# Attention GRU: the score copies and the row selector move from VectorE to ScalarE

## The chip, the cores and the metric

One Trainium2 chip, one core. The metric is device microseconds (us) of one execution of the program. All data is fp32; the matrix products of the recurrence are split in high and low parts (fp32r). Engines are named as in the profile: PE (TensorE), DVE (VectorE), ACT (ScalarE), POOL (GpSimd), SP (the queue that issues DMAs).

## The reference

```
aw  = einsum('bti,hi->bth', targets, W_w) + W_b
att = softmax(sum(aw * history, -1), axis=1)       # over t
xu, xr, xg = history @ {xu,xr,xg}_w.T + bias
for t in range(200):
    u = sigmoid(xu_t + h @ hu_w.T + hu_b) * att_t
    r = sigmoid(xr_t + h @ hr_w.T + hr_b)
    g = tanh(xg_t + r * (h @ hg_w.T + hg_b))
    h = (1 - u) * h + u * g
out = concat([h, targets[:, 0]]) @ ln2_w.T + ln2_b
```

B = 1024 sequences, T = 200 steps, 128 inputs, 128 hidden units.

## The kernel before

The 1024 sequences are two groups of 512 (N). The attention comes first, then the recurrence.

**Attention.** A unit is one step t of one group: four products of 128 sequences, each 128 x 129 (`unit_a` on PE, line 411, into a ring of four PSUM banks with the names h_ps, h_ps, u_ps, xg_ps), and four fused multiply-and-sum instructions on DVE (`unit_a`, line 778), each of which leaves 128 dot products in one column of `s_dots`. PE is at most two units ahead of DVE: half h of unit j waits until DVE has done half h of unit j-2 (semaphore `a_dots`, which counts halves, plus 4 from two memsets). 20 units are one turn of a loop (BODY = 20, j = 0 to 19). Ten turns are group 0 (turn 0 is written out on some engines), ten are group 1. The inputs come in chunks of 5 units, 2.56 MB each, into four buffers (`pair_buf`), reloaded by SP when `a_dots` says that a buffer's units are done. `s_dots` has two halves of 10 units; `keep_dots` (line 787) copies a full half (128 x 4 x 10) to its place in `scores`: at j = 1 the second half of the turn before, at j = 11 the first half of this turn. The softmax of group 0 runs in the first turn of group 1.

**Early rows.** In the turns of group 1 the first ten recurrence steps of group 0 (LEAD = 10, called early attention rows here) run between the units, one in a turn. In turn i PE does, ahead of unit j: the history part of the update gate (j = 2, `update_of_history`, lines 446 to 448), of the reset gate (j = 5), the state's part of the reset gate (j = 8, lines 452 to 456), of the update gate (j = 10), the attention row (j = 12, `att_row`: the row times `sel`, lines 441, 442), the state's part of the candidate (j = 13), and the candidate's history part (j = 16). `sel` is column i of the identity spread over 128 columns (`select`, line 850 on DVE, at j = 3 of turn i). ACT splits the history of turn i in `split_pre` (`x_hi`, line 636), POOL makes `x_lo` of it (`split_low`, line 310), and PE's work at j = 2 waits for `x_lo` (`xl_done`). POOL then makes the new state in three instructions (lines 320, 323, 325), ACT rounds it (`pre_round`, line 640), POOL makes `h_lo` (line 330), and PE waits for that at j = 8.

**Recurrence.** After the attention a loop of slots, each a step of one group, ends the program.

Every engine works strictly in the order of its program, which is written out by hand. Semaphore waits stand in it where they are written.

Of the kernel before, what the change touches and what calls it, by code (L numbers as in the profile page):

```python
# [6 lines left out]
ACT = mybir.ActivationFunctionType  # L7
AX = mybir.AxisListType
ENGINE = mybir.EngineType
# [3 lines left out]
P = 128  # L13
# [4 lines left out]
def bass_attention_gru(nc, pair, targ0, w_att_in, w_all, out):  # L18
    G, CH, H, _, _, N = pair.shape
    T = CH * TC  # L20
    KB = N // P
    BUFS = 4
    BODY = BUFS * TC
    A_ITERS = T // BODY
    UNITS = G * T
    SLOTS = 2 * G * TC
    HALF = BODY // 2
# [4 lines left out]
    V_BANKS = 4  # L32
# [16 lines left out]
    with ExitStack() as ctx:  # L49
        def sb(name, shape, dt=F32):  # L50
            return ctx.enter_context(nc.sbuf_tensor(name, shape, dt))

        def sem(name):
            return ctx.enter_context(nc.semaphore(name))
# [16 lines left out]
        ident = sb("ident", [P, P])  # L71
# [9 lines left out]
        sel = sb("sel", [P, P], F32R)  # L81
# [3 lines left out]
        s_dots = [sb(f"s_dots{i}", [P, KB, HALF]) for i in range(2)]  # L85
        scores = sb("scores", [P, KB, G * T])
# [36 lines left out]
        ident_ready = sem("ident_ready")  # L123
# [9 lines left out]
        a_dots = sem("a_dots")  # L133
        a_sum = sem("a_sum")
# [12 lines left out]
        sel_ready = sem("sel_ready")  # L147
        row_mm = sem("row_mm")
# [464 lines left out]
        def _(act):  # L613
            nc.scalar.preload_act_table(ACT.Exp)

            def split_early(s, x):
                nc.scalar.activation(x_hi[s][:, :], x, ACT.Copy).then_inc(early_hi, 1)

            def softmax_exp(g):
                act.wait_ge(sm_max, g + 1)  # L620
                for k in range(KB):
                    last = nc.scalar.activation(scores[:, k, g * T:(g + 1) * T], scores[:, k, g * T:(g + 1) * T],
                                                ACT.Exp, bias=neg_max[:, g, k:k + 1],
                                                accum_out=exp_sum[:, g, k:k + 1])
                last.then_inc(sm_exp, 1)

            def evict_att(g):
                act.wait_ge(att_tp, 2 * g + 1)
                nc.scalar.activation(attT_lo[:, g, :], attT_lo_ps[g][:, :], ACT.Copy).then_inc(attT_lo_out, 1)

            def evict_row(t):
                act.wait_ge(row_mm, t + 1)
                nc.scalar.activation(row_sb[:, :], row_ps[:, :], ACT.Copy).then_inc(row_out, 1)

            def split_pre(t, x):
                nc.scalar.activation(x_hi[x_pre][:, :], x, ACT.Copy).then_inc(xh_done, 1)

            def pre_round(t):
                act.wait_ge(pre_step, t * 3 + 3)
                nc.scalar.activation(h_hi[0][:, :], h_pre[:, :], ACT.Copy).then_inc(hh_done, 1)  # L640

            def candidate(n, q, dst, cols):
                act.wait_ge(xg_mm, n + 1)
                nc.scalar.activation(dst[:, cols], xg_ps[q][:, cols], ACT.Tanh, bias=bias(B_XG)).then_inc(g_done, 1)  # L644

            def reset_gate(n, q, cols):
                act.wait_ge(r_mm, n + 1)
                nc.scalar.activation(r_sb[q][:, cols], r_ps[:, cols], ACT.Sigmoid, bias=gate_bias[:, 1:2])\  # L648
                    .then_inc(r_done, 1)

            def update_gate(n, q, bank_of, cols):
                act.wait_ge(u_mm, n + 1)
                nc.scalar.activation(u_sb[q][:, cols], u_ps[bank_of][:, cols], ACT.Sigmoid, bias=gate_bias[:, 0:1])\  # L653
                    .then_inc(u_done, 1)
# [42 lines left out]
            nc.scalar.activation(w_hi[:, :], w_nat[:, 0:6 * P], ACT.Copy).then_inc(w_hi_ready, 1)  # L697
            act.wait_ge(keep_x, 2)
            split_pre(0, x_kept[:, 0, :])
            act.wait_ge(pair_in[0], (A_ITERS + 1) * DMA)  # L700
            split_early((MAIN + 3) % XB, pair_buf[0][:, 0, HIST, :])
            split_early((MAIN + 1) % XB, pair_buf[0][:, 1, HIST, :])
# [3 lines left out]
            reset_gate(0, 0, FULL)  # L706
            update_gate(0, 0, 0, FULL)
            evict_att(0)
            act.wait_ge(attT_lo_out, 1)
            nc.scalar.activation(row_hi[:, :], attT_lo[:, 0, :], ACT.Copy).then_inc(row_hi_ready, 1)  # L710
            reset_gate(1, 1, FULL)
# [3 lines left out]
            act.wait_ge(rg_done, 2)  # L715
            candidate(1, 0, g_open, FULL)
            with nc.Fori(1, A_ITERS, engines=(ENGINE.Activation,), hint_back_edge=True) as i:
                act.wait_ge(xg_mm, i + 1)
                split_pre(i, x_kept[:, bass.ds(i, 1), :].rearrange("p a n -> p (a n)"))
                pre_round(i - 1)  # L720
                reset_gate(i + 1, 0, FULL)
                update_gate(i + 1, 0, 0, FULL)
                evict_row(i)
                candidate(i + 1, 0, g_pre, FULL)
            nc.scalar.preload_act_table(ACT.Exp)
# [41 lines left out]
        def _(dve):  # L767
# [3 lines left out]
            def unit_a(first, i, j):  # L771
                b = j // TC
                for h in range(2):
                    v = v_ring[2 * (j % 2) + h]
                    dve.wait_ge(a_v, i * (2 * BODY) + (2 * (first + j) + h + 1))
                    for m in range(2):
                        k = 2 * h + m
                        last = nc.vector.tensor_tensor_reduce(  # L778
                            out=prod_junk[:, j % 2, k, :], in0=v[:, m * VC:m * VC + P],
                            in1=pair_buf[b][:, j % TC, TARG, k * P:(k + 1) * P], scale=1.0,  # L780
                            scalar=v[:, m * VC + P:m * VC + P + 1], op0=ALU.mult, op1=ALU.add,
                            accum_out=s_dots[j // HALF][:, k, j % HALF:j % HALF + 1])
                    last.then_inc(a_dots, 1)

            def keep_dots(i, at, p):
                dve.wait_ge(a_dots, i * (2 * BODY) + (2 * (at + HALF) + V_BANKS))
                nc.vector.tensor_copy(scores[:, :, bass.ds(i * BODY + at, HALF)], s_dots[p][:, :, :]).then_inc(a_sum, 1)

            def dots(first, i, j, opening=False):
                if j == 1 and not opening:  # L790
                    keep_dots(i, first - HALF, 1)
                if j == HALF and not opening:
                    dve.wait_ge(a_sum, i * 2 + 2 * (first // BODY))
                if j == HALF + 1:
                    keep_dots(i, first, 0)
                unit_a(first, i, j)

            def softmax_max(g):
                dve.wait_ge(a_sum, (g + 1) * 2 * A_ITERS)
                nc.vector.reduce_max(neg_max[:, g, :], scores[:, :, g * T:(g + 1) * T], AX.X, negate=True)\  # L800
                    .then_inc(sm_max, 1)
# [44 lines left out]
                dve.wait_ge(r_done, n + 1)  # L846
                nc.vector.tensor_scalar(xg_ps[0][:, :], r_sb[q][:, :], bias(B_HG), None, ALU.mult).then_inc(rg_done, 1)

            def select(t):
                nc.vector.tensor_copy(sel[:, :], ident[:, t].to_broadcast([P, P])).then_inc(sel_ready, 1)  # L850

            def slot(i, j):
                n, g = i * SLOTS + (MAIN + j), j % G
                keep_part(n - 1, 1 - g, h_ps[1 - g], FULL, n - (MAIN + 1))
                new_part(n - 1, 1 - g, FULL)
                state(n - 1, 1 - g, h_ps[1 - g], FULL)
                reset_state(n, g, FULL)
                low_state(1 - g, FULL, n)
# [12 lines left out]
            for j in range(BODY):  # L871
                if j == 2:
                    softmax_max(0)
                if j == 4:
                    select(slice(0, 1))
                if j == TC:
                    softmax_inverse(0)
                    softmax_scale(0)
                if j == 10:
                    evict_att_hi()  # L880
                if j == 13:
                    dve.wait_ge(xg_set, 1)
                    opening_reset(0, 0)
                if j == 17:
                    dve.wait_ge(g_done, 1)
                    opening_reset(1, 1)
                dots(T, 0, j)
            with nc.Fori(1, A_ITERS, engines=(ENGINE.DVE,), hint_back_edge=True) as i:
                for j in range(BODY):
                    if j == 3:  # L890
                        dve.wait_ge(row_mm, i)
                        select(bass.ds(i, 1))
                    if j == 14:
                        dve.wait_ge(g_done, i + 1)
                        dve.wait_ge(r_done, i + 2)
                        dve.wait_ge(g_mm, i)
                        nc.vector.scalar_tensor_tensor(out=xg_ps[0][:, :], in0=hg_ps[:, :], scalar=bias(B_HG),
                                                       in1=r_sb[0][:, :], op0=ALU.add, op1=ALU.mult).then_inc(rg_done, 1)
                    dots(T, i, j)
            keep_dots(0, UNITS - HALF, 1)  # L900
            softmax_max(1)
            softmax_inverse(1)
            nc.vector.tensor_tensor(att_first[:, :], scores[:, :, T], exp_inv[:, 1, :], ALU.mult)\
# [76 lines left out]
```

## Time and profile before

| | |
|---|---|
| median of 3 runs | 2187.88 us (2185.9 to 2188.17) |
| profiled execution, time | 2188.07 us |
| its span | 2186.3 us |
| PE busy | 2096.4 us (96%) |
| DVE busy | 1781.8 us (81%) |
| ACT busy | 1251.1 us (57%) |
| POOL busy | 1074.0 us (49%) |
| HBM read | 415.04 MB |
| mean granted TensorE clock | 0.996 |

The span has four stages by the timeline: group 0 of the attention (to 257 us), group 1 with the early rows (to 504.95 us, the last copy of dots), a transition (to about 560 us), and the recurrence. Busy shares are means over stages with different limits, so each stage is read by itself. Matmuls are pipelined: their durations overlap, and the distance of two starts is what one costs.

### The profile page before, as it was taken

To read this page: it belongs to the slowest core of one execution; us is meant where nothing else is said; L and a number is where in the kernel's file an instruction comes from. 1 tells how busy PE (TensorE), PEld (TensorE's weight loads), DVE (VectorE), ACT (ScalarE), POOL (GpSimd) and SP (SyncE) were. 2 spreads that over 40 slices of the span, in tenths; PEclk is the share of its full clock that TensorE was granted. 3 is DMA by queue.
4 is the path that set the end of the run, shared out by engine and by line. 5 is a ranking of instruction groups with operands and counts; after the bars stand their busy time and mean duration, and the time that the engine had idled before them with its cause. 6 is when DMAs were issued, how large, how long until landed. Compare 5 with 4: busy or idle time off the path is not lost.

```text
span 2186.3 us, 35809 instructions
## 1 busy us (share of the span) xinstructions
PE 2096.4 (96%) x10600; PEld 1746.4 (80%) x10600; DVE 1781.8 (81%) x5272; ACT 1251.1 (57%) x2072; POOL 1074.0 (49%) x856
## 2 busy tenths in 40 slices
PE   6888799998999999999999999999999999999988
PEld 6777799987788888888888888888888888888776
DVE  7999899997777777777777777777777777777766
ACT  1000111115677777777777777777777777777665
POOL 0000033324566666666666666666666666666553
PEclk9999999999999999999999999999999999999999
DMA  9999999996342343244234234333323423423310
GB/s 409 430 429 430 429 422 429 428 427 228 121 169 96 120 141 122 98 139 147 96 120 168 96 120 148 116 103 137 144 96 125 163 96 120 158 106 108 133 49 10
DMA packets 76570, 416.81 MB, mean 191 GB/s; under 512 B 4072, under 2 KB 4200, under 8 KB 55032
## 3 DMA queue, kind: packets, MB, share of 16 engines
q1 hardware_dynamic: 76536, 416.40, 49.4%
q8 instruction: 16, 0.26, 0.0%
q14 instruction: 18, 0.15, 0.0%
HBM read 415.04 MB, written 1.34 MB: 190 GB/s over the span
## 4 chain that ended last, share of the span: by engine, by line
PE 79%; DMA 10%; DVE 4%; issue 2%; POOL 1%; ACT 1%; SPq 0%; POOLq 0%; DVEq 0%
DMA pair_buf<-in_pair 10%; PE xg_ps L446 4%; PE r_ps L456 4%; PE xg_ps L448 4%; PE xg_ps L447 4%; PE r_ps L452 4%; PE r_ps L453 4%; PE u_ps L446 4%; PE u_ps L447 4%; PE u_ps L448 4%; PE r_ps L448 4%; PE hg_ps L453 4%; PE r_ps L446 4%; PE hg_ps L452 4%; PE hg_ps L456 4%; PE u_ps L452 4%
## 5 line engine op out<-in xcount | busy, mean ns | idle before, releaser
L310 POOL TENSOR_TENSOR x_lo<-pair_buf,x_hi 128x512 fp32r<-128x512 f32 x386 | 500.2, 1296 | 662.4 <-ACT x_hi L662 662.4
L338 POOL TENSOR_TENSOR ua<-u,att_bc 128x512 f32<-128x512 f32 (+1 forms) x398 | 508.2, 1277 | 21.8 <-ACT u L653 21.8
L644 ACT ACTIVATE xg_ps<-xg_ps,w_nat 128x512 f32<-128x512 f32 (+1 forms) x398 | 259.6, 652 | 366.9 <-PE xg_ps L448 366.7
L821 DVE SCALAR_TENSOR_TENSOR keep<-ua,h_ps 128x512 f32<-128x512 f32 (+1 forms) x397 | 268.4, 676 | 228.9 <-POOL ua L338 228.3
L842 DVE TENSOR_TENSOR h_lo<-h_ps,h_hi 128x512 fp32r<-128x512 f32 (+1 forms) x397 | 270.0, 680 | 101.1 <-ACT h_hi L658 96.2
L653 ACT ACTIVATE u<-u_ps,gate_bias 128x512 f32<-128x512 f32 (+1 forms) x409 | 278.1, 680 | 93.6 <-PE u_ps L456 93.6
L648 ACT ACTIVATE r<-r_ps,gate_bias 128x512 f32<-128x512 f32 (+1 forms) x409 | 278.0, 680 | 88.0 <-PE r_ps L456 69.3
L837 DVE SCALAR_TENSOR_TENSOR xg_ps<-hg_ps,w_nat,r 128x512 f32<-128x512 f32 (+1 forms) x398 | 293.4, 737 | 10.9 <-PE hg_ps L456 7.2
L831 DVE TENSOR_TENSOR h_ps<-xg_ps,keep 128x512 f32<-128x512 f32 (+1 forms) x395 | 272.0, 688 | 13.5
L826 DVE TENSOR_TENSOR xg_ps<-ua,xg_ps 128x512 f32<-128x512 f32 (+1 forms) x398 | 269.6, 677 | 7.8 <-ACT xg_ps L644 7.8
L411 PE MATMUL h_ps<-w_att,pair_buf 128*128 128x129 f32 x1600 | 223.4, 283 | 37.6 <-DMA pair_buf<-in_pair 36.1
L778 DVE CUSTOM_DVE_ANT_0 prod_junk<-h_ps,pair_buf 128x128 f32<-128x128 f32 x800 | 236.3, 351 | 22.8 <-PE h_ps L411 22.3
L411 PEld LDWEIGHTS h_ps<-w_att,pair_buf 128*128 128x128 f32 x1600 | 201.4, 192 | 50.6 <-DVE s_dots L778 31.5
L662 ACT ACTIVATE x_hi<-pair_buf 128x512 fp32r<-128x512 f32 x386 | 240.7, 624 | 0.0
L658 ACT ACTIVATE h_hi<-h_ps 128x512 fp32r<-128x512 f32 (+1 forms) x397 | 231.4, 583 | 9.5 <-DVE h_ps L831 9.5
L446 PE MATMUL xg_ps<-x_hi,w_lo 128*128 128x512 f32 (+1 forms) x409 | 163.0, 398 | 12.2 <-DVE xg_ps L837 11.4
L452 PE MATMUL r_ps<-h_hi,w_hi 128*128 128x512 f32 (+1 forms) x407 | 161.4, 397 | 4.4 <-ACT h_hi L658 4.3
L456 PE MATMUL r_ps<-h_lo,w_hi 128*128 128x512 f32 (+1 forms) x407 | 160.9, 395 | 2.9 <-DVE h_lo L842 2.5
L446 PE MATMUL u_ps<-x_hi,w_lo 128*128 128x512 f32 (+1 forms) x409 | 161.1, 394 | 2.2 <-POOL x_lo L310 2.2
L448 PE MATMUL r_ps<-x_lo,w_hi 128*128 128x512 f32 (+1 forms) x409 | 159.9, 391 | 2.6 <-issue 2.6
L446 PE MATMUL r_ps<-x_hi,w_lo 128*128 128x512 f32 (+1 forms) x409 | 161.1, 394 | 0.0
L452 PE MATMUL hg_ps<-h_hi,w_hi 128*128 128x512 f32 (+1 forms) x407 | 160.4, 394 | 0.0
(106 smaller groups left out, 4188.9 us busy)
## 6 DMA issues: line engine op xcount, KB each, us to landing
pair_buf<-in_pair SPq DMA_DIRECT2D x70, 2560.0 KB, 17.6
pair_buf<-in_pair SPq DMA_DIRECT2D x78, 1280.0 KB, 8.4
att_bc<-att_dram SPq DMA_DIRECT2D x77, 1280.0 KB, 7.1
pair_buf<-in_pair SPq DMA_DIRECT2D x10, 1536.0 KB, 14.3
pair_buf<-in_pair SPq DMA_DIRECT2D x10, 1024.0 KB, 16.3
att_bc<-att_dram SPq DMA_DIRECT2D x1, 1024.0 KB, 4.7
w_nat<-in_w_all SPq DMA_DIRECT2D x1, 515.5 KB, 26.9
att_dram<-attT_lo SPq DMA_DIRECT2D x2, 256.0 KB
```

The costliest lines, as they stand in the source:

```text
L310: nc.gpsimd.tensor_tensor(x_lo[s][:, :], x, x_hi[s][:, :].bitcast(F32), ALU.subtract)\
L338: nc.gpsimd.tensor_tensor(ua_sb[q][:, cols], u_sb[q][:, cols], att_bc[g][:, c, t % TC, cols], ALU.mult)\
L411: last = nc.tensor.matmul(v[:, k * VC:k * VC + P + 1], pair_buf[b][:, j % TC, HIST, (2 * h + k) * P:(2 * h + k + 1) * P], w_att[:, :], sta ...
L446: nc.tensor.matmul(dst[:, cols], lo(w), x_hi[s][:, cols], start=start, stop=False, skip_group_check=True)
L448: return nc.tensor.matmul(dst[:, cols], hi(w), x_lo[s][:, cols], start=False, stop=stop, skip_group_check=True)
L452: nc.tensor.matmul(dst[:, cols], hi(w), h_hi[g][:, cols], start=start, stop=False, skip_group_check=True)
L456: return nc.tensor.matmul(dst[:, cols], hi(w), h_lo[g][:, cols], start=False, stop=True, skip_group_check=True)
L648: nc.scalar.activation(r_sb[q][:, cols], r_ps[:, cols], ACT.Sigmoid, bias=gate_bias[:, 1:2])\
L653: nc.scalar.activation(u_sb[q][:, cols], u_ps[bank_of][:, cols], ACT.Sigmoid, bias=gate_bias[:, 0:1])\
L831: nc.vector.tensor_tensor(dst[:, cols], xg_ps[q][:, cols], keep_sb[q][:, cols], ALU.subtract)\
L837: nc.vector.scalar_tensor_tensor(out=xg_ps[q][:, cols], in0=hg_ps[:, cols], scalar=bias(B_HG), in1=r_sb[q][:, cols], op0=ALU.add, op1=ALU. ...
L842: nc.vector.tensor_tensor(h_lo[g][:, cols], h_ps[g][:, cols], h_hi[g][:, cols].bitcast(F32), ALU.subtract).then_inc(hl_done, 1)
```

## The change

`keep_dots` and `select` are now functions of ACT; only the very last copy stays on DVE. DVE gets a wait for `a_sum` (copies done) at j = 0 beside the one that it had at j = 10. ACT does the copies of group 0 in a loop of its own, ahead of `split_early`; in group 1 it has in each turn the second half's copy and `select` at the head, and the first half's copy behind `update_gate`.

```diff
+            def keep_dots(i, at, p):
+                act.wait_ge(a_dots, i * (2 * BODY) + (2 * (at + HALF) + V_BANKS))
+                nc.scalar.activation(scores[:, :, bass.ds(i * BODY + at, HALF)], s_dots[p][:, :, :], ACT.Copy)\
+                    .then_inc(a_sum, 1)
+            def select(t):
+                nc.scalar.activation(sel[:, :], ident[:, t].to_broadcast([P, P]), ACT.Copy).then_inc(sel_ready, 1)
...
             split_pre(0, x_kept[:, 0, :])
+            act.wait_ge(ident_ready, 1)
+            select(slice(0, 1))
+            keep_dots(0, 0, 0)
+            with nc.Fori(1, A_ITERS, engines=(ENGINE.Activation,), hint_back_edge=True) as i:
+                keep_dots(i, -HALF, 1)
+                keep_dots(i, 0, 0)
+            keep_dots(0, T - HALF, 1)
             act.wait_ge(pair_in[0], (A_ITERS + 1) * DMA)
             split_early((MAIN + 3) % XB, pair_buf[0][:, 0, HIST, :])
...
             evict_att(0)
+            keep_dots(0, T, 0)
...
             with nc.Fori(1, A_ITERS, engines=(ENGINE.Activation,), hint_back_edge=True) as i:
+                keep_dots(i, T - HALF, 1)
+                act.wait_ge(row_mm, i)
+                select(bass.ds(i, 1))
                 act.wait_ge(xg_mm, i + 1)
                 split_pre(i, x_kept[:, bass.ds(i, 1), :].rearrange("p a n -> p (a n)"))
                 pre_round(i - 1)
                 reset_gate(i + 1, 0, FULL)
                 update_gate(i + 1, 0, 0, FULL)
+                keep_dots(i, T, 0)
                 evict_row(i)
                 candidate(i + 1, 0, g_pre, FULL)
...
             def dots(first, i, j, opening=False):
-                if j == 1 and not opening:
-                    keep_dots(i, first - HALF, 1)
+                if j == 0 and not opening:
+                    dve.wait_ge(a_sum, i * 2 + (2 * (first // BODY) - 1))
                 if j == HALF and not opening:
                     dve.wait_ge(a_sum, i * 2 + 2 * (first // BODY))
-                if j == HALF + 1:
-                    keep_dots(i, first, 0)
                 unit_a(first, i, j)
...
-                    if j == 3:
-                        dve.wait_ge(row_mm, i)
-                        select(bass.ds(i, 1))
...
-            keep_dots(0, UNITS - HALF, 1)
+            dve.wait_ge(a_dots, 2 * UNITS + V_BANKS)
+            nc.vector.tensor_copy(scores[:, :, UNITS - HALF:UNITS], s_dots[1][:, :, :]).then_inc(a_sum, 1)
```

The loop of ACT over the turns of group 1, before, from its head to its branch:

```order
L717 ISA
L636 ISA [waits xg_mm]
L636 ACTIVATE x_hi<-att_bc 128x512
L639 ISA
L640 ACTIVATE h_hi<-h_fin 128x512 [waits pre_step]
L647 REGISTER_ALU
L648 ACTIVATE r<-r_ps,gate_bias 128x512 [waits r_mm]
L653 ACTIVATE u<-u_ps,gate_bias 128x512 [waits u_mm]
L633 ACTIVATE keep<-r_ps 128x512 [waits row_mm]
L644 ACTIVATE keep<-xg_ps,w_nat 128x512 [waits xg_mm]
```

The same loop on the same engine now (its first rows):

```order
L733 ISA
L621 ISA [waits a_dots]
L621 ACTIVATE scores<-s_dots 128x4x10
L625 ISA [waits row_mm]
L625 ACTIVATE sel<-ident 128x128
L737 REGISTER_ALU
L644 ISA [waits xg_mm]
L644 ACTIVATE x_hi<-att_bc 128x512
L647 ISA
L648 ACTIVATE h_hi<-h_fin 128x512 [waits pre_step]
```

The instruction that makes `x_hi` stood first in the turn behind a wait for `xg_mm` only; it now stands behind the copy, which waits for `a_dots`, and the selector.

## Rows read from the trace of the kernel before

**Rows 1.** Stretches; columns: length, busy (instructions) by engine, PEclk, DMA share, GB/s.

```profile
200.00:250.00 50.00, 40.31 (x325) 38.22 (x324) 46.49 (x335) 0.00 (x0) 0.00 (x0) 1.00 1.00 428
289.03:504.95 215.92, 213.21 (x1610) 198.87 (x1608) 210.45 (x1470) 35.69 (x55) 70.60 (x57) 1.00 0.98 414
...
600.00:1000.00 400.00, 400.00 (x1717) 321.44 (x1716) 318.29 (x477) 290.43 (x476) 243.47 (x191) 1.00 0.37 128
```

**Rows 2.** The chain of waits (start us, us, what): pieces of the attention.

```profile
437.69 17.39 DMA pair_buf<-in_pair
...
462.17 17.37 DMA pair_buf<-in_pair
...
504.95 1.24 DVE scores L787
```

**Rows 3.** Timeline at the seam of two turns (start, us), DVE and PE.

```profile
336.17 0.08 DVE L778 DVE_READ_ACCUMULATOR2_ANT s_dots<- 128x1 f32 x1
...
336.30 0.71 PE L411 MATMUL xg_ps<-w_att,pair_buf 128*128 128x129 f32 x4
...
336.74 0.19 PEld L446 LDWEIGHTS u_ps<-x_hi,w_lo 128*128 128x128 f32 x1
...
337.56 0.61 PE L411 MATMUL h_ps<-w_att,pair_buf 128*128 128x129 f32 x4
```

**Rows 4.** Timeline of ACT, POOL and PE in the same turns.

```profile
313.71 0.63 ACT L640 ACTIVATE h_hi<-h_fin 128x512 fp32r<-128x512 f32 x1 [5.42 <-POOL h_fin L325]
...
331.28 0.62 ACT L636 ACTIVATE x_hi<-att_bc 128x512 fp32r x1
337.32 0.63 ACT L640 ACTIVATE h_hi<-h_fin 128x512 fp32r<-128x512 f32 x1 [5.42 <-POOL h_fin L325]
...
332.09 1.27 POOL L310 TENSOR_TENSOR x_lo<-att_bc,x_hi 128x512 fp32r<-128x512 f32 x1 [4.33 <-ACT x_hi L636]
338.11 1.27 POOL L330 TENSOR_TENSOR h_lo<-h_fin,h_hi 128x512 fp32r<-128x512 f32 x1 [0.82 <-ACT h_hi L640]
...
343.63 0.48 PE L452 MATMUL r_ps<-h_hi,w_hi 128*128 128x512 f32 x1
```

**Rows 5.** Middle of a turn: busy time of the stretch, and DVE's timeline there.

```profile
313.10:327.80 14.70, 14.70 (x115) 13.96 (x115) 14.35 (x106) 2.60 (x4) 3.14 (x3) 1.00 1.00 426
...
327.76 0.36 DVE L778 CUSTOM_DVE_ANT_0 prod_junk<-u_ps,pair_buf 128x128 f32<-128x128 f32 x1 [0.34 <-PE u_ps L411]
328.87 0.76 DVE L897 SCALAR_TENSOR_TENSOR xg_ps<-hg_ps,w_nat,r 128x512 f32<-128x512 f32 x1
```

**Rows 6.** Groups of DVE, 260 to 480 us (count, busy us, mean ns).

```profile
L787 DVE COPY scores<-s_dots 128x40 f32 x16 | 3.5, 216 | 0.0
L850 DVE CAST sel<-ident 128x128 fp32r x8 | 2.2, 272 | 0.0
```

**Rows 7.** Groups of ACT, whole span (count, busy us, mean ns).

```profile
L622 ACT ACTIVATE scores<-scores,neg_max 128x200 f32<-128x200 f32 x8 | 3.6, 450 | 6.6 <-DVE neg_max L800 6.6
...
L697 ACT ACTIVATE w_hi<-w_nat 128x768 fp32r<-128x768 f32 x1 | 0.8, 847 | 6.2 <-DMA w_nat<-in_w_all 6.2
```

**Rows 8.** Timeline at the start of group 1, ACT and PE.

```profile
256.50 1.15 ACT L617 ACTIVATE x_hi<-pair_buf 128x512 fp32r<-128x512 f32 x2 [224.63 <-DMA pair_buf<-in_pair]
...
260.98 0.50 PE L446 MATMUL u_ps<-x_hi,w_lo 128*128 128x512 f32 x1 [2.24 <-POOL x_lo L310]
```

**Rows 9.** Timeline of PE where it stood over 2 us later on.

```profile
553.11 0.50 PE L456 MATMUL r_ps<-h_lo,w_hi 128*128 128x512 f32 x1 [2.23 <-DVE h_lo L842]
...
2113.13 0.50 PE L446 MATMUL xg_ps<-x_hi,w_lo 128*128 128x512 f32 x1 [2.03 <-DVE xg_ps L837]
```

**Rows 10.** Busy time of the 5 us around such waits (columns as in rows 1).

```profile
259.00:264.00 5.00, 3.02 (x21) 2.84 (x22) 4.31 (x21) 2.21 (x9) 1.93 (x2) 1.00 1.03 437
553.00:558.00 5.00, 4.89 (x14) 3.91 (x15) 3.51 (x7) 2.38 (x4) 2.56 (x2) 0.66 0.00 2
2113.00:2118.00 5.00, 4.87 (x14) 3.87 (x15) 3.03 (x6) 2.09 (x4) 1.20 (x1) 0.66 0.78 264
```

More of the change, by code:

```diff
@@ L783, in unit_a @@
                     last.then_inc(a_dots, 1)
-            def keep_dots(i, at, p):
-                dve.wait_ge(a_dots, i * (2 * BODY) + (2 * (at + HALF) + V_BANKS))
-                nc.vector.tensor_copy(scores[:, :, bass.ds(i * BODY + at, HALF)], s_dots[p][:, :, :]).then_inc(a_sum, 1)
             def dots(first, i, j, opening=False):
-                if j == 1 and not opening:
-                    keep_dots(i, first - HALF, 1)
+                if j == 0 and not opening:
+                    dve.wait_ge(a_sum, i * 2 + (2 * (first // BODY) - 1))
                 if j == HALF and not opening:
                     dve.wait_ge(a_sum, i * 2 + 2 * (first // BODY))
-                if j == HALF + 1:
-                    keep_dots(i, first, 0)
                 unit_a(first, i, j)
@@ L847, in opening_reset @@
                 nc.vector.tensor_scalar(xg_ps[0][:, :], r_sb[q][:, :], bias(B_HG), None, ALU.mult).then_inc(rg_done, 1)
-            def select(t):
-                nc.vector.tensor_copy(sel[:, :], ident[:, t].to_broadcast([P, P])).then_inc(sel_ready, 1)
             def slot(i, j):
@@ L873, in _ @@
                     softmax_max(0)
-                if j == 4:
-                    select(slice(0, 1))
                 if j == TC:
```

## The prediction, made before the changed kernel was run

> **What bounds the kernel now.** I read the stretches first [rows 1]. In group 0 of the attention (200 to 250 us) the DMA share is 1.00 at 428 GB/s while DVE is busy 46.49 of 50 us and PE 40.31: the inputs' arrival sets the pace. In the turns of group 1 (289.03 to 504.95 us, nine turns) PE is busy 213.2 and DVE 210.5 of 215.9 us, and the DMA share is 0.98: three resources are nearly full. In the recurrence (600 to 1000 us) PE has no gap at all. Then the chain of waits [rows 2]: toward the end of group 1 a piece of input arrival comes once a turn, at 437.69 and 462.17, so a turn that waits for its inputs takes 24.48 us; and the stage ends with DVE's last copy at 504.95. A turn that has its inputs is shorter: ACT's rounding of the state (line 640) starts at 313.71 and 337.32, 23.61 us apart [rows 4]. So input arrival leaves 24.48 - 23.61 = 0.87 us a turn unused.
>
> Next, the seam of two turns, since the change puts something there [rows 3]. DVE ends the last unit of a turn at 336.17 + 0.08 = 336.25; call that the seam. PE's second half of unit j = 1 waited for exactly this and starts at 336.30. PE then goes straight to the early row's history part (line 446) at 336.74, 0.49 us behind the seam. It found x_lo ready since 332.09 + 1.27 = 333.36, because ACT had made x_hi at 331.28, 5 us ahead of the seam [rows 4]. Last, what PE does after that: from 313.10 to 327.80, the same stretch one turn earlier, it is busy 14.70 of 14.70 us, and DVE then waits 0.34 us for PE at 327.76 [rows 5]. So PE sets the pace from its start on the history part to unit 13, and DVE from there to the seam.
>
> **The change, part by part.**
>
> *DVE loses work.* In a turn of group 1 it loses two copies of 0.216 and a selector of 0.272 us [rows 6], about 0.7 us. In group 0 this is hidden by the inputs' arrival (share 1.00), so I take nothing. In group 1 all three stand at j = 1, 3 and 11, in the part that PE paces, so they are worth nothing either; if PE had spare time there, the most they could bring is 0.7 us a turn, and the arrival would cap it at the last turn or so. One new wait at j = 0 is for a copy made ten units earlier; nothing.
>
> *ACT gets a wait in front of work that PE needs.* This is the term that counts. At the head of turn i the copy waits for `a_dots` at the end of turn i-1: the same count that PE's second half of unit 1 waits for, the seam. Behind it in ACT's order stand `select`, then `split_pre`, which until now ran 5 us before the seam. Behind that is x_lo on POOL, and behind that PE's work at j = 2. From the seam on:
> - release of the copy 0.05 (as PE's, 336.25 to 336.30) and a register instruction that now carries the wait, about 0.07;
> - copy, 128 x 40, and selector, 128 x 128. ACT has no such shape. Its copies of 512 and 768 columns take 620 and 847 ns [rows 4, 7], 0.89 ns a column, which extrapolates to 0.20 and 0.28 us; successive ACT instructions overlap by 0.1 us, so they hold up the next by 0.1 to 0.14 and 0.2. The bounds are nothing below, and above 0.45 each (the Exp over 200 columns, [rows 7]). I take 0.34 for both, by the extrapolation;
> - x_hi start to x_lo start 332.09 - 331.28 = 0.81, x_lo 1.27 [rows 4], release 0.05.
>
> Together 0.12 + 0.34 + 0.81 + 1.27 + 0.05 = 2.6 us from seam to history part, where it was 0.49: 2.1 us more (bounds 1.8 and 2.7). PE has nothing else to do in this time, since its order is fixed; DVE has unit 0, unit 1 and then stands. From PE's start to the next seam it was 23.61 - 0.49 = 23.12 us, and PE paces the larger part of that, so nothing is caught up. A turn becomes 23.12 + 2.6 = 25.7 us, and it is then over the arrival's 24.48, so the arrival no longer adds. Nine turns: 231.3 against 215.9 us, that is **+15.4 us** (bounds 13 and 21).
>
> The cover behind that: the second user of the late x_lo is the state's chain on POOL, since its queue makes x_lo first. From the end of x_lo to the end of h_lo is 338.11 + 1.27 - 333.36 = 6.0 us; PE wants h_lo at 343.63, which is 6.9 us after its start at 336.74. The margin is 0.9 us, so this wait stays hidden, but it is the next one to be late.
>
> *The copy behind update_gate* waits for the end of unit 9; PE is at unit 11 then, and the row that ACT evicts next is made at j = 12. Nothing. *The copy ahead of split_early*: the inputs landed at 256.50 and ACT began at once [rows 8]; the copy now waits for the last dots of group 0, about 0.4 us later, and takes its own time, so PE's history part (260.98, waiting 2.24 us for x_lo) comes some 0.5 us later. DVE wins back about 0.3 in this turn. I take +0.3, bounds 0 and 1. *The last copy* stays as it is.
>
> *PE's clock.* A new gap of 2.6 - 0.66 = 1.9 to 2.0 us opens on PE in nine turns (its last four matmuls of unit 1 start 0.05 us behind the seam and take 0.61, as the four at 337.56 [rows 3]; with the bounds 1.6 to 2.6). The gaps of 2.23 us before 553.11 and 2.03 before 2113.13 [rows 9] were both followed by a fall to half clock (1.2 instead of 2.4 GHz): the mean granted clock of the five us is 0.66 [rows 10], so 5 x 0.34 x 2 = 3.4 us ran at half, which loses 1.7 us of matmul work. The gap of 2.24 us before 260.98 [rows 8] was not: clock 1.00 [rows 10]. So two of three gaps of this length cost 1.7 us each, and in this stage PE sets the pace right after the gap, so the loss is felt in full. My gap is at the short end of the three, so I take a little less than two in three: five of nine, **+8.5 us** (bounds 0 and 15). Some matmuls are bound by weight loads, so a fall may cost 1.5.
>
> The rule that speaks against this term: the Trainium skill, "TensorE: Matmul & The Clock Gate", section "Why this matters for your kernels", asks only that gaps longer than this one be avoided. By that rule no turn would lose its clock and the term would be 0; the trace disagrees at 2113.13, after 2.03 us, and I follow the trace.
>
> Sum, against the profiled execution's own 2188.07: + 15.4 + 0.3 + 8.5 = 2212.3. The median of the runs is 0.2 below that execution, so **2212.1 us**. The transition and the recurrence start later by the same amount and do not change.
>
> **The rivals.**
> - *The clock holds in every turn.* PE is late but never slowed: 2187.9 + 15.7 = 2203.6 us. For it: the gap before 260.98, and that mine is shorter than all three. Chance 0.25.
> - *The clock falls in every turn* (a fixed rhythm can bring each gap to the same point of whatever the chip watches): 2203.6 + 9 x 1.7 = 2218.9 us. Chance 0.15.
> - *The late x_lo is covered*, the side of no loss. The place is PE's work at j = 2. A turn has 0.87 us of slack against arrival, and if DVE's saved 0.7 us counted, the seam itself would come earlier. If x_lo came within 0.49 + 0.87 = 1.4 us of the seam, arrival would still set the turn, and only the last turn would show DVE's saving: 2187 us. Against it: x_lo's own instruction and the one before it on ACT take 0.81 + 1.27, more than 1.4 without the copy. Only if the copy were released before the seam, or PE did not wait there, could it hold. Chance 0.05.
> - *The state's chain is late too.* If copy and selector take their upper bound or h_lo comes more than 0.9 us later than I work out, each turn loses a further 0.5: about 2217 us. Chance 0.05.
>
> **How the numbers follow.** My forecast of some falls has 0.5; the others as given. The range reaches over the rivals of the clock on both sides, from 2203.6 less 1.6 for the bounds of the chain to 2218.9 plus 1: 2202 to 2220. A measurement here tells 0.2% (4.4 us) from no change. Slower by more than that: all but the covered case, 0.94. Within 0.2%: 0.04. Faster: 0.02, for a gain that no row shows room for, as the arrival of the inputs stands in front of DVE's saving.
>
> **What would show it.** Right: PE's first wait for x_lo (line 310) grows from one time to ten, some 2 us each; ACT's x_hi of the turn stands behind the copy; the distance of ACT's state roundings is 25.7 us, or 27.4 with a fall; the DMA share of group 1 falls under 0.98; the granted clock is under 1.00 in that stage; the last copy starts near 529 us. Wrong: turns of 24.5 us with x_lo ready ahead of PE; or a time above 2222, which would need a second wait in the turn; or a change in the recurrence.

## The result, and the profile after

The changed kernel takes **2225.9 us** (median of 6 runs, 2224.7 to 2226.57), the kernel before, on the same chip, 2187.95 us (2185.9 to 2188.17). The ratio is 1.0176, with a 95% interval of 1.0162 to 1.0189. The direction was forecast, but the time lies 5.9 us above the range. The profiled execution's span is 2222.9 us against 2186.3, so 36.6 us are to be found, and its granted clock is 0.987 against 0.996.

First the seam that the prediction turned on, in the timeline of the changed kernel (start us, us, engine, line, operation, idle time before it and what ended it):

```profile
315.24 0.09 DVE L798 DVE_READ_ACCUMULATOR2_ANT s_dots<- 128x1 f32 x1
...
315.47 0.24 ACT L621 ACTIVATE scores<-s_dots 128x40 f32 x1 [5.01 <-DVE s_dots L798]
315.61 0.29 ACT L625 ACTIVATE sel<-ident 128x128 fp32r x1
315.81 0.61 ACT L644 ACTIVATE x_hi<-att_bc 128x512 fp32r x1
...
316.61 1.26 POOL L310 TENSOR_TENSOR x_lo<-att_bc,x_hi 128x512 fp32r<-128x512 f32 x1 [9.77 <-ACT x_hi L644]
...
317.93 0.50 PE L446 MATMUL u_ps<-x_hi,w_lo 128*128 128x512 f32 x1 [1.83 <-POOL x_lo L310]
...
318.86 1.92 PE L411 MATMUL h_ps<-w_att,pair_buf 128*128 128x129 f32 x8
...
319.96 0.35 DVE L798 CUSTOM_DVE_ANT_0 prod_junk<-h_ps,pair_buf 128x128 f32<-128x128 f32 x1 [2.42 <-PE h_ps L411]
```

The chain is the one forecast, step for step: the seam is at 315.33, then copy, selector, x_hi and x_lo, and PE's history part starts at 317.93, 2.60 us behind the seam, where it was 0.49 [rows 3] (that is its weight load; its first matmul came 0.52 behind). PE stands 1.83 us, and then DVE stands 2.42 us for PE. The line behind the gap shows the second cost. Its eight matmuls take 1.92 us, where the same eight take 1.06 at 322.14: PE is at half clock there. PE's waits from 262 to 535 us are now those below (us in total, times, longest); x_lo had one such wait before [rows 8].

```profile
PE u_ps L446 <- POOL x_lo L310: 19.2, 10, 2.8
```

ACT's roundings of the state, which are one turn apart, stand 27.24 us apart (294.63, 321.83, 349.06, 376.30 ... 512.50), and so do the seams in all nine turns (288.12 to 533.23). Before it was 23.61 [rows 4], and 24.46 in the last four turns:

```profile
321.83 0.63 ACT L648 ACTIVATE h_hi<-h_fin 128x512 fp32r<-128x512 f32 x1 [5.41 <-POOL h_fin L325]
...
349.06 0.63 ACT L648 ACTIVATE h_hi<-h_fin 128x512 fp32r<-128x512 f32 x1 [5.42 <-POOL h_fin L325]
```

The granted clock of the six us from the start of the history part, and of the six after them (columns as in rows 1):

```profile
317.93:323.93 6.00, 6.00 (x32) 5.69 (x33) 3.51 (x23) 0.63 (x1) 5.00 (x4) 0.72 0.96 395
323.93:329.93 6.00, 6.00 (x50) 5.74 (x49) 5.71 (x41) 0.83 (x2) 0.00 (x0) 1.00 0.98 365
```

It is 0.72, so 0.28 x 6 x 2 = 3.4 us at 1.2 GHz instead of 2.4, and 1.00 again behind that. The six us from each of the nine starts of the history part at a late x_lo (290.72 to 508.59) have this same 0.72. DVE's last copy, the end of the stage, starts at 533.27, where it stood at 504.95 [rows 2]: **+28.3 us** of the 36.6.

The other 8.3 us come later, in slots that the change does not touch. The chain of waits shows them (start us, us, what):

```profile
584.91 0.62 DVE xg_ps L840
585.52 0.02 issue
585.55 0.20 DVE h_ps L845
585.75 6.44 issue
592.19 0.77 DVE xg_ps L851
592.96 0.04 issue
593.00 0.79 PE xg_ps L446
...
636.93 0.59 ACT h_hi L666
637.52 5.86 issue
```

"issue" is time in which an engine waits for nothing that the profile shows. DVE stands 5.95 us ahead of 592.19 and ACT 6.01 us ahead of 643.53, and PE for them:

```profile
592.19 0.76 DVE L851 SCALAR_TENSOR_TENSOR xg_ps<-hg_ps,w_nat,r 128x512 f32<-128x512 f32 x1 [5.95 <-issue]
...
593.00 0.79 PE L446 MATMUL xg_ps<-x_hi,w_lo 128*128 128x512 f32 x1 [5.68 <-DVE xg_ps L851]
...
643.53 0.66 ACT L652 ACTIVATE xg_ps<-xg_ps,w_nat 128x512 f32<-128x512 f32 x1 [6.01 <-issue]
644.85 0.50 PE L446 MATMUL r_ps<-x_hi,w_lo 128*128 128x512 f32 x1 [3.64 <-ACT r L656]
```

What happens meanwhile? SP issues a reload of inputs just before each (issue records of SP's queue), and in the last two microseconds of each gap packets of an instruction queue, q14, go by among the data's: they start 1.83 and 1.07 us ahead of DVE's instruction, and 1.73 us ahead of ACT's. The two rows with q1 and q14 belong to 590.5 to 591.5 us (queue, kind: packets, MB, share of 16 engines):

```profile
584.37 0.36 SPq L224 DMA_DIRECT2D att_bc<-att_dram  x1
584.98 0.56 SPq L210 DMA_DIRECT2D pair_buf<-in_pair  x1
585.80 0.51 SPq L224 DMA_DIRECT2D att_bc<-att_dram  x1
...
q1 hardware_dynamic: 182, 0.37, 103.3%
q14 instruction: 1, 0.01, 1.9%
```

Slots of the recurrence are 4.20 us apart by ACT's tanh (line 652: 604.87, 609.07). Around the first gap it starts at 583.86, 594.69 and 600.67, so two slots take 10.83 + 5.98 us, 8.4 over their 2 x 4.20; around the second at 634.24, 643.53, 648.05, 653.05 and 657.25, 6.2 over. That is more than PE's gaps of 5.68 and 3.64 us, since the clock falls behind both (0.50 from 593 to 598 us, 0.66 from 645 to 650). The kernel before has two such stalls of its own, ahead of 553.11 and of 2113.13 [rows 9]. By the same distances they cost 4.0 and 3.5 us, and the changed kernel has neither. 8.4 + 6.2 - 4.0 - 3.5 = 7.1 of the 8.3 us.

These are not all the stalls of this kind. The changed kernel has a third one on DVE, right behind one of PE itself; the kernel before has the same one on PE, and one on DVE in the first turn of group 1 (changed kernel, then before):

```profile
2077.86 0.40 PE L448 MATMUL r_ps<-x_lo,w_hi 128*128 128x512 f32 x1 [2.60 <-issue]
2081.35 0.70 DVE L840 TENSOR_TENSOR xg_ps<-ua,xg_ps 128x512 f32<-128x512 f32 x1 [4.09 <-issue]
```

```profile
2037.80 0.39 PE L448 MATMUL r_ps<-x_lo,w_hi 128*128 128x512 f32 x1 [2.61 <-issue]
272.38 0.08 DVE L778 DVE_READ_ACCUMULATOR2_ANT s_dots<- 128x1 f32 x1 [2.10 <-issue]
```

Around PE's, the slots lose 4.1 us in the changed kernel and 4.3 in the one before, so they are no part of the difference.

So two theories go to the chip. **Late x_lo:** ACT's wait at the head of a turn delays x_lo, and PE's gap brings down the clock in every turn. **Program fetch:** DVE and ACT wait for the next piece of their own programs where its fetch meets a reload; the change moved those places, as it takes 13 instructions from DVE's program and adds 22 to ACT's, by a count that no row here shows. The rivals are that copies and selector are simply dear on ACT, and that the late gaps come from DMA traffic or from the copies, wherever the programs lie.

### The profile page after: what moved, and what is told of

Same layout as the page of the kernel before. It is cut to its first block, busy times and chain, and to the rows that moved or that the text cites. A ratio compares the mean times of both kernels' runs of the same rounds, so it can differ in the third digit from the quotient of the medians.

```text
span 2222.9 us, 35882 instructions
## 1 busy us (share of the span) xinstructions
PE 2111.0 (95%) x10600; PEld 1761.8 (79%) x10600; DVE 1778.4 (80%) x5223; ACT 1260.1 (57%) x2121; POOL 1072.6 (48%) x856
## 4 chain that ended last, share of the span: by engine, by line
PE 79%; DMA 8%; DVE 6%; issue 3%; POOL 2%; ACT 1%; SPq 0%; DVEq 0%; ACTq 0%; POOLq 0%
DMA pair_buf<-in_pair 8%; PE xg_ps L446 4%; PE u_ps L446 4%; PE r_ps L456 4%; PE r_ps L452 4%; PE r_ps L453 4%; PE r_ps L448 4%; PE u_ps L452 4%; PE u_ps L448 4%; PE u_ps L453 4%; PE u_ps L456 4%; PE hg_ps L453 4%; PE hg_ps L456 4%; PE hg_ps L452 4%; PE u_ps L447 4%; PE r_ps L446 4%
## 5 line engine op out<-in xcount | busy, mean ns | idle before, releaser
L411 PE MATMUL h_ps<-w_att,pair_buf 128*128 128x129 f32 x1600 | 229.8, 288 | 36.2 <-DMA pair_buf<-in_pair 35.6
L411 PEld LDWEIGHTS h_ps<-w_att,pair_buf 128*128 128x128 f32 x1600 | 209.3, 198 | 47.4 <-DVE s_dots L798 28.3
L452 PE MATMUL u_ps<-h_hi,w_hi 128*128 128x512 f32 (+1 forms) x407 | 160.7, 395 | 0.0
```

The costliest lines, as they stand in the source:

```text
L411: last = nc.tensor.matmul(v[:, k * VC:k * VC + P + 1], pair_buf[b][:, j % TC, HIST, (2 * h + k) * P:(2 * h + k + 1) * P], w_att[:, :], sta ...
L452: nc.tensor.matmul(dst[:, cols], hi(w), h_hi[g][:, cols], start=start, stop=False, skip_group_check=True)
```

## The experiments

### Copies and selector on ACT, behind pre_round (e1_behind)

```diff
 with nc.Fori(1, A_ITERS, engines=(ENGINE.Activation,), hint_back_edge=True) as i:
-    keep_dots(i, T - HALF, 1)
-    act.wait_ge(row_mm, i)
-    select(bass.ds(i, 1))
     act.wait_ge(xg_mm, i + 1)
     split_pre(i, ...)
     pre_round(i - 1)
+    keep_dots(i, T - HALF, 1)
+    act.wait_ge(row_mm, i)
+    select(bass.ds(i, 1))
     reset_gate(i + 1, 0, FULL)
```

> The change with ACT's turn in another order: the second half's copy and the selector stand behind the rounding of the state (pre_round) instead of at the head, so that nothing waits for a_dots ahead of x_hi. Same instructions in the same numbers as the change. Theory 1 (the wait at the head of ACT's turn makes x_lo late and lets the clock fall; the rest of the loss is instruction fetch in the opening of the recurrence, by where the code lies): the turns take 23.6 to 24.5 us as before, no wait of PE for x_lo over 0.3 us, no fall of the clock in the turns, the attention's last copy starts at 504 to 506 us; the 10 us lost later stay, so 2196 to 2200 us. Rival (the copies and the selector themselves, or the new wait of DVE, cost the time, wherever they stand): above 2212 us. If the loss behind the attention was only a consequence of the late turns: 2187 to 2190 us.

2196.24 us (2195.12 to 2197.33), against 2187.59 before, ratio 1.0040 (1.0025 to 1.0054). ACT's timeline of a turn:

```profile
314.07 0.63 ACT L648 ACTIVATE h_hi<-h_fin 128x512 fp32r<-128x512 f32 x1 [5.43 <-POOL h_fin L325]
314.61 0.22 ACT L621 ACTIVATE scores<-s_dots 128x40 f32 x1
314.73 0.29 ACT L625 ACTIVATE sel<-ident 128x128 fp32r x1
...
331.52 0.62 ACT L644 ACTIVATE x_hi<-att_bc 128x512 fp32r x1
337.57 0.63 ACT L648 ACTIVATE h_hi<-h_fin 128x512 fp32r<-128x512 f32 x1 [5.42 <-POOL h_fin L325]
```

The turn is 23.50 us with the same three instructions on ACT, and x_hi is early again. The attention ends where it ended before. So the copies cost nothing on ACT; their place did. But 8.65 us stay, and both gaps stay (5.97 us ahead of 563.07 on DVE, 5.99 ahead of 614.19 on ACT): they do not belong to the longer attention.

### The wait alone, in the kernel before (e2_wait_only)

```diff
 with nc.Fori(1, A_ITERS, engines=(ENGINE.Activation,), hint_back_edge=True) as i:
+    act.wait_ge(a_dots, i * (2 * BODY) + (2 * T + V_BANKS))
     act.wait_ge(xg_mm, i + 1)
     split_pre(i, ...)
```

> The kernel before, with one wait more: ACT waits for the end of the turn before (a_dots) ahead of x_hi in the turns of group 1. No copy and no selector is moved. Theory 1: PE's history part starts 2.2 us behind the seam instead of 0.5, so a turn is 25.3 us without a fall of the clock and 26.9 with one; nine turns make 12 to 26 us more than before: 2200 us if the clock holds everywhere, 2214 if it falls in every turn. The instruction fetch behind it stays about as it was, since only one instruction is added. Rival (the work moved to ACT is what costs): within 3 us of 2188.

2200.83 us (2198.61 to 2202.16), ratio 1.0062 (1.0046 to 1.0079). The count waited for is that of the previous turn's end. The wait without copies and selector gives turns of 25.39 us and PE gaps of 1.61 us, and the stage ends 11.9 us later. The clock is 1.00 in the six us behind each of the nine gaps; the rows are those of the second:

```profile
316.03 0.50 PE L446 MATMUL u_ps<-x_hi,w_lo 128*128 128x512 f32 x1 [1.61 <-POOL x_lo L310]
...
316.84 1.05 PE L411 MATMUL h_ps<-w_att,pair_buf 128*128 128x129 f32 x8
...
316.08:322.08 6.00, 6.00 (x47) 5.73 (x48) 4.59 (x34) 0.63 (x1) 4.99 (x4) 1.00 0.95 406
```

### PE kept at work in the gap (e3_warm)

The change, with seven matmuls ahead of the wait for x_lo whose result is overwritten:

```diff
 # PE, group 1, j == 2, ahead of the history part
+pe.wait_ge(u_done, i + 1)
+for _ in range(7):
+    nc.tensor.matmul(u_ps[0][:, :], hi(XU), w_hi[:, 0:N], start=True, stop=True, skip_group_check=True)
```

> The change, and PE does seven dummy products of 128 x 512 (1.6 us at full clock, into the bank that the history part overwrites) ahead of its wait for x_lo, so that its gap is filled and nothing is made earlier. The seven products are work that the reference doesn't ask for. Theory 1 (in every one of the nine turns the clock falls because of the gap, for about 1.6 us of lost work): clock 1.00 in the turns, a turn of 25.6 instead of 27.2 us, together 14 us less than the change: 2212 us. Rival (the clock has nothing to do with it, the late x_lo alone makes the 27.2): no less than the change, 2226 or more by the added products.

2215.0 us (2213.55 to 2216.03), ratio 1.0127 (1.0110 to 1.0144). x_lo is as late as in the change (history part at 317.93 in both traces), but the turn is 25.62 us instead of 27.24, and the clock from 317.95 to 323.95 is 1.00. So the falls cost 1.62 us a turn, 14.6 in nine. The two gaps behind the attention stay (6.08 and 6.17 us).

The span is shorter by 11.2 us only, not by 14.6, and two rows say where the rest went. In the first turn of group 1 PE waits 2.76 us for x_lo ahead of 261.74, where it has no added work, and the clock of the six us behind that is 0.72; in the change the same gap (2.75 us ahead of 261.56) is followed by 1.00. That turn is 1.6 us longer. And PE's stall for nothing that the profile shows is 5.70 us, where it was 2.60; its slots lose 8.2 us instead of 4.1:

```profile
317.93 0.50 PE L446 MATMUL u_ps<-x_hi,w_lo 128*128 128x512 f32 x1 [0.25 <-POOL x_lo L310]
...
2062.58 0.79 PE L453 MATMUL r_ps<-h_hi,w_lo 128*128 128x512 f32 x1 [5.70 <-issue]
```

The time is 3 us above the expected 2212. That the added instructions moved the places in PE's own program too is likely; no run moved them alone.

### 22 more instructions on ACT, in the kernel before (e4_act_code)

One-column copies into a tile that nothing reads, ahead of `split_early`.

> The kernel before, with 22 added instructions of one column each on ACT in its idle time of group 0, so that ACT's program has as many instructions as in the change and all of its code behind that place lies as far back. What they write is never read. Theory 1 (part of the later loss is that ACT waits for its own instructions in the opening of the recurrence, where the fetch meets a reload of inputs): a gap of ACT of about 6 us released by nothing, some 3.6 us of it on PE, and 2190 to 2193 us. Rival (the gap has to do with the late turns): 2188 us.

2187.75 us (2186.81 to 2189.16), ratio 1.0001 (0.9992 to 1.0011). There is no gap on ACT, so the expectation missed: the length of ACT's program alone does not bring it. A packet of q14 goes by at 598.32 us that the kernel before does not have, so it is taken for ACT's; the reloads are issued at 591.48 and from 601.12 on, so it falls between them. In this trace it is the place of the fetch against the reload that differs from the change. That asked for runs that move the place.

### Moving the programs' places, copies behind pre_round (e5 to e8)

All are e1_behind with one-column copies into tiles that nothing reads: on DVE ahead of group 0's loop, on ACT behind the first `keep_dots`.

```diff
+for k in range(13):                      # DVE: e5_dve_code, e8_both_code
+    nc.vector.tensor_copy(pad_d[:, k:k + 1], w_nat[:, k:k + 1])
+for k in range(24):                      # ACT: e6 (24), e7 and e8 (48)
+    nc.scalar.activation(pad_a[:, k:k + 1], w_nat[:, k:k + 1], ACT.Copy)
```

> e1_behind with 13 one-column tensor_copy instructions more on DVE (into a tile that nothing reads), ahead of group 0's loop, so that DVE's program is as long as that of the kernel before. Theory (the 5.97 us in which DVE waits for nothing at 563.07 is DVE waiting for the next piece of its own program, whose fetch meets the reload of the input buffers; 13 instructions fewer moved that piece): DVE's gap there falls to about 3 us, PE's beside it from 5.73 to about 2.3 us, ACT's 6 us gap near 614 stays, and the time falls by 3 to 4 us from 2196.2, to about 2192.5. Rival (the gap is set by DMA traffic or by ACT's copies, not by where DVE's program lies): gap 6 us and about 2196.

> e1_behind with 24 one-column copies more on ACT (into a tile that nothing reads), between the first keep_dots and group 0's loop. Theory (ACT's 5.99 us gap near 614 is a fetch of its program that lands among the packets of a reload of inputs): ACT reaches the piece's border at another time, so the gap goes from 614 and PE's 3.62 us with it, about 2191; DVE's gap near 563 stays at 6 us. Rival (the gap comes from the added loop or copies themselves): it stays where it is, about 2196.

> As e6_act_code24 with 48 instead of 24 instructions. Theory: the gap of ACT depends on where the piece's border falls against the reloads and not on how many instructions there are, so 48 may give another place; a smooth growth with their number would speak against it. About 2191 if no reload is met, 2196 if one is; DVE's gap near 563 stays at 6 us in both.

> e1_behind with both: 13 instructions more on DVE and 48 more on ACT. Theory: the two gaps are independent; DVE's falls to about 3 us, ACT's is as in e7_act_code48; the time is that of e7_act_code48 less 3 to 4 us, 2187 to 2188 if ACT's gap is gone, that is, the kernel before. Rival (something else of the change costs time behind the attention): over 2190 with both gaps gone.

| run | us | ratio to before (95%) | DVE gap near 563 | ACT gap near 614 |
|---|---|---|---|---|
| e1_behind | 2196.24 | 1.0040 (1.0025 to 1.0054) | 5.97 | 5.99 |
| e5_dve_code | 2187.61 | 0.9997 (0.9987 to 1.0006) | none | 5.94 |
| e6_act_code24 | 2189.6 | 1.0007 (0.9998 to 1.0017) | 6.02 | none |
| e7_act_code48 | 2189.77 | 1.0006 (0.9996 to 1.0016) | 5.99 | none |
| e8_both_code | 2181.81 | 0.9969 (0.9958 to 0.9981) | none | none |

More instructions, less time. Each engine's pads remove that engine's gap at this place and leave the other's; e5 removed all of DVE's there where I had expected 3 us of it to stay, and e8_both_code came 5 to 6 us under its expected 2187 to 2188. What the pads do is move a place, not remove it: with DVE's 13, a stall stands in the first turn of group 1, where e1_behind has none (2.19 us ahead of 272.54 in e5_dve_code, and in e8_both_code):

```profile
270.96 0.08 DVE L802 DVE_READ_ACCUMULATOR2_ANT s_dots<- 128x1 f32 x1 [2.42 <-issue]
```

In ratios, DVE's place is worth 0.0043, ACT's 0.0033 and both 0.0071, near their sum. 24 and 48 instructions on ACT do the same, so it is no matter of their number. The stretch from 560 to 700 us, first of e1_behind, then of e8_both_code:

```profile
560.00:700.00 140.00, 131.94 (x548) 105.47 (x549) 102.46 (x153) 92.14 (x152) 76.61 (x60) 0.96 0.31 112
```

```profile
560.00:700.00 140.00, 140.00 (x602) 112.48 (x601) 111.51 (x168) 101.85 (x167) 85.55 (x68) 1.00 0.39 141
```

PE busy 140.00 of 140.00 us, clock 1.00. The Trainium skill, "Runtime: NRT & Kernel Launch", section "Instruction fetch mechanics", says that the sequencer fetches its program in blocks over a DMA queue of its own, at a cost that is mostly hidden. This stretch of e8_both_code agrees; in the changed kernel two fetches of it are not hidden, 5.95 and 6.01 us. That the engine's own place in its program makes the gap is shown by the four runs. That the reload is what makes the fetch slow is argued and was not tried by moving a reload, but the traces agree with it. The thirteen of them have 29 such stalls of DVE and ACT of over 2 us behind 260 us. In each, a packet of q14 starts 1.7 to 2.2 us ahead of the engine's next instruction, however long the stall. The nine of 5.9 to 6.2 us are exactly those with three issues of a reload 6.4 to 8.9 us ahead of their end; the other 20 are of 2.1 to 4.1 us and have one such issue or none. A full DMA by itself does not make a long one: in the kernel before, the stall ahead of 272.38 is 2.10 us at a DMA share of 1.09 (270 to 272.4 us).

### The change itself, with the same pads (e9_change_code)

> The change itself, its order of ACT's work untouched, with the 13 + 48 one-column instructions of e8_both_code. Theory (late x_lo in the turns and fetches behind the attention are two independent costs): turns of 27.2 us and the end of the attention near 535.5 as in the change, but no 5.95 us gap of DVE near 592 and no 6.01 us gap of ACT near 643; time 2225.9 less what the same instructions took off e1_behind (14.4 us), about 2212. Rival (the gaps belong to the longer attention and come back elsewhere): over 2220.

2202.49 us (2199.0 to 2203.66), ratio 1.0057 (1.0041 to 1.0074). Both gaps are gone, as expected. But the time is 9.5 us below the 2212 expected, and the larger part of that is in the turns: x_lo is as late as ever (1.83 us), yet three turns take 27.24 us and the other six 25.6. Two of them, by ACT's roundings and by the windows from the start of the history part:

```profile
352.85 0.63 ACT L650 ACTIVATE h_hi<-h_fin 128x512 fp32r<-128x512 f32 x1 [5.42 <-POOL h_fin L327]
380.09 0.63 ACT L650 ACTIVATE h_hi<-h_fin 128x512 fp32r<-128x512 f32 x1 [5.42 <-POOL h_fin L327]
...
407.34 0.63 ACT L650 ACTIVATE h_hi<-h_fin 128x512 fp32r<-128x512 f32 x1 [5.43 <-POOL h_fin L327]
432.94 0.63 ACT L650 ACTIVATE h_hi<-h_fin 128x512 fp32r<-128x512 f32 x1 [5.43 <-POOL h_fin L327]
```

```profile
348.95:354.95 6.00, 6.00 (x32) 5.73 (x33) 3.75 (x24) 0.63 (x1) 5.01 (x4) 0.72 0.95 406
...
403.44:409.44 6.00, 6.00 (x47) 5.74 (x48) 4.58 (x33) 0.63 (x1) 4.98 (x4) 1.00 0.99 421
```

The same gap in the same loop of one execution is followed by a fall at 348.95 and by none at 403.44. Six falls of nine are missing against the change, 6 x 1.63 = 9.8 us. What decides whether a gap of 1.83 us brings the clock down is not its length alone. What else does stays open. The traces show two differences ahead of the turns. PE's gap of 2.74 us ahead of 261.62 is followed by a clock of 0.66 over five us, while in the change one of 2.75 is followed by 1.00. And here a moved place fell into the first turn of group 1, where DVE stood 2.23 us for nothing that the profile shows, and PE for it. The clock from 262 to 290 us was 0.82 (1.00 in the change):

```profile
272.52 0.08 DVE L802 DVE_READ_ACCUMULATOR2_ANT s_dots<- 128x1 f32 x1 [2.23 <-issue]
```

That put the first rounding 5.4 us later (300.06 against 294.63); the clock then fell behind the second to the fourth gap and no more. Together -9.8 + 5.4 = -4.4 us, and the last copy is at 528.86 instead of 533.27, 4.4 us earlier. The remaining 17.2 us of the shorter span (2201.3 against 2222.9) lie behind it. The two gaps with their falls were 14.6 of them. By the same distances of ACT's tanh, the stall of DVE ahead of 2081.35, which is gone too, was 1.6, and the transition has 1.1 us less.

### The places moved in the kernel before (e10, e11)

The same copies on DVE in the kernel before, 13 and 26 of them.

> The kernel before with 13 one-column copies more on DVE at the same place. Theory (e8_both_code is faster than before only because its DVE fetches meet no transfer, not because the copies moved): before's own gap of DVE (3.08 us at 552.36, 2.23 us on PE) and the one at 2112.32 go or move, and the time is 2182 to 2186. Rival (the copies' move is what made e8_both_code faster): no change, 2188, or worse where the position is bad, up to 2193.

> As e10_before_dve13 with 26. Theory: another position of the same fetch; the time follows whether DVE's gap near 552 is there (2188 or more) or not (2182 to 2186), not the number of instructions. Rival: as before, 2188, whatever the position.

2185.62 us (ratio 0.9989, 0.9980 to 0.9999) and 2188.65 us (0.9997, 0.9988 to 1.0007). The kernel's own gaps on DVE move. Behind the attention they are 3.08 us ahead of 552.36 and 2.27 ahead of 2112.32 before, 2.48 ahead of 538.20 with 13, and 2.91 ahead of 539.45 and 2.34 ahead of 2086.82 with 26. The one in the first turn of group 1 stays in all three (2.10, 2.30 and 2.33 us), but with either number of copies PE stands 3.2 us for DVE there, and the seam behind that turn is 2.3 and 4.2 us later than before. e8_both_code has that one too (2.42 us), and none behind the attention. Neither position reaches it, and moving DVE's program in the kernel before gives 0.11% at best here (interval 0.01 to 0.20). That e8_both_code owes its 0.31% to places alone is likely, as its turn of 23.50 us is no more than 0.1 below that of before; a kernel before without any such gap behind the attention was not run.

## Why the prediction was wrong

- **Late x_lo: right, in mechanism and nearly in size.** 2.6 us from seam to history part was forecast, 2.60 is measured; a turn of 25.7 without a fall, and e3_warm has 25.62. What it was compared with was 0.96 us short: the stretch of nine turns begins at 289.03, which is two turns of 23.61 back from the seam at 336.25, but DVE's dots of the first turn end earlier, and the turn behind them takes 24.57 us, to 312.64:

```profile
287.99 0.08 DVE L778 DVE_READ_ACCUMULATOR2_ANT s_dots<- 128x1 f32 x1
```

  Nine turns of 25.62 are 230.6 against 216.85 us: +13.7, where +15.4 was forecast. Copy and selector took 0.24 and 0.29 us, for 0.20 and 0.28. The rival "covered" needed x_lo within 1.4 us of the seam.
- **Clock: right in kind and in price, mis-sized in number.** A fall costs 1.62 us (forecast 1.7). But "five of nine", +8.5, was nine of nine, +14.6. I had made a share from three gaps of other places; in a loop whose turns are alike the cases are not independent draws. And the three were not all: behind 260 us the trace of the kernel before has six gaps of PE over 2 us, and [rows 9] leaves out three (one of them is the 2.61 ahead of 2037.80):

```profile
527.12 0.80 PE L446 MATMUL xg_ps<-x_hi,w_lo 128*128 128x512 f32 x1 [3.80 <-DVE xg_ps L837]
2127.14 0.38 PE L452 MATMUL r_ps<-h_hi,w_hi 128*128 128x256 f32 x1 [3.45 <-ACT h_hi L658]
```

  The granted clock of the five us behind 527.12, 2037.80 and 2127.14 is 0.71, 0.66 and 0.66. That makes five falls in six, not two in three, and the same sum with that share would have been an estimated 9 x 5/6 x 1.7 = 12.8 us. The rival "falls in every turn" said this, with a chance of 0.15. e9_change_code shows that it need not be so: three of nine with the same gap. The page cited ahead of the result, the Trainium skill's "TensorE: Matmul & The Clock Gate", section "Why this matters for your kernels", asks only that longer gaps be avoided, and by it there would have been no fall at all; the traces disagree, at 1.83 us, in all nine turns of the change and in three of e9_change_code.
- **Sum of the attention:** 13.7 + 14.6 = 28.3, and +28.3 at the last copy. The third term, +0.3 for the first turn of group 1, came to nothing: from the last dots of group 0 to its end that turn takes 31.21 us before and 31.19 now. Forecast were 24.2 in all, with the last copy near 529; it came at 533.27.
- **"The transition and the recurrence start later by the same amount and do not change": this step failed.** They cost 8.3 us more, a term that the sum put at nothing. The change alters the length of two engines' programs, and so where in the slots each engine runs out of fetched instructions. Two of these places fell upon a reload of inputs. The kernel before showed the signs: DVE's 3.08 us of "issue" ahead of 552.36, behind the wait in [rows 9], and PE's own 2.61 ahead of 2037.80. I read those waits for the clock alone and did not ask what had held DVE.
- **The whole.** The misses are -1.7 for x_lo, +6.1 for the clock, -0.3 for the first turn and +8.3 behind the attention, 12.4 us together between 2212.3 and the profiled 2224.7; that execution is the fastest of the six, 1.2 us under their median.
- **The range.** The rival "falls in every turn" gives 2218.9; with the 8.3 us behind the attention it is 2227.2, close to 2225.9. The high end of 2220 left no room for a cost outside the turns, and "a time above 2222 would need a second wait in the turn" looked for it in the wrong place.

## What to carry to other kernels

A cheap instruction put on an idle engine costs what its wait costs to everything queued behind it: moved behind the work that PE needs, the same copies were free. A change of instruction counts moves the places of the programs' fetches; look for "issue" gaps on the critical path before crediting or blaming the edit, and try a few idle instructions to move them. When a gap in a loop may bring down TensorE's clock, price none, some and all of the turns as cases of their own, not a mean (nine of nine fell in the change, three of nine in e9_change_code), and take every gap of the trace into the sample.

## What was not expected of the hardware

- **Fetching a program among data transfers** held DVE for 5.95 and ACT for 6.01 us. With the pads no gap was left from 560 to 700 us, and the granted clock and PE's busy time were full there; a shorter one of DVE, 2.42 us, came up in the first turn of group 1. 61 instructions that do nothing made e8_both_code 0.7% faster than e1_behind, and 0.31% faster than the kernel before by the medians (2181.81 against 2188.38 us), the fastest version here. Its profiled execution, the slowest of its seven, has a span 3.1 us under that of the kernel before.
- **Gaps of one length, different clocks:** 1.83 us was followed by half clock for 3.4 us in nine turns of nine in the change and in three of nine in e9_change_code; 1.61 us never was, in nine turns of e2_wait_only. So it is with longer ones: 2.75 us in the first turn of group 1 was followed by 1.00 in the change and by 0.72 in e3_warm, and PE's 2.60 ahead of 2077.86 by 1.00 over five us where the 2.61 of the kernel before was followed by 0.66.
